# Local attention: three batches of distances and closeness held instead of two, gathers moved into the choice two batches on, the third FP4 input put between the last two gathers

## The diff under test

`near` and `weight` hold three batches. ScalarE scales the queries of batch 2 right after the roots of the query norms, TensorE makes the distances of batch 2 after the values and before the Hebbian product, and ScalarE copies them and takes their closeness before it copies the Hebbian product. In the loop the distances, copies and closeness of batch b + 3 stand where those of b + 2 stood. VectorE takes the query norms after the second group of batch 0 instead of the first, gathers batch b - 2 after the first group of the choice of batch b, multiplies a chunk by the queries right after its second gather, and ends with gather 6, the FP4 input of chunk 2, gather 7 and the last decode output.

```diff
--- before.py
+++ after.py
@@ -1489,15 +1489,16 @@
         q_T = D.take([TP])
         q_sq = D.take([TP])
         scaled = D.take([2, NH1, BATCH])
-        near = D.take([2, 16, WK])
-        weight_odd = D.take([16, WK])
+        near = D.take([3, 16, WK])
+        weight_more = D.take([2, 16 * WK])
         key_norm = D.take([2, P])
         query_norm = D.take([4, 2 * WK])
         sums = D.take([2, NCH])
         scratch3 = packs[3]
         left = packs[0][:, 2 + 384:2 + 384 + 16 * FOLD].rearrange("p (a b) -> p a b", a=16)
         left_all = scratch3[:, 2560:2560 + EXACT * WK].rearrange("p (a b) -> p a b", a=EXACT)
-        weight = (scratch3[:, 0:16 * WK].rearrange("p (a b) -> p a b", a=16), weight_odd)
+        weight = [a.rearrange("p (a b) -> p a b", a=16)
+                  for a in (scratch3[:, 0:16 * WK], weight_more[:, 0, :], weight_more[:, 1, :])]
         w_T = scratch3[:, 1536:1536 + 1024].rearrange("p (a b) -> p a b", a=2)
         ctx_T = hn[:, :, :].rearrange("p t c -> p (t c)")
         heb_T = h[:, :, :].rearrange("p t c -> p (t c)")
@@ -1555,7 +1556,7 @@
                     v.tensor_scalar(scaled[:, b, k, :], q_T[:, PAD + b * BATCH:PAD + (b + 1) * BATCH],
                                     hsel_2m[:, k:k + 1], None, ALU.mult).then_inc(sem("first_scaled"), 1)
             for b in range(NBT):
-                nb = near[:, b % 2, :, :]
+                nb = near[:, b % 3, :, :]
                 exact = EXACT if b == 0 else 0
 
                 def fold(g):
@@ -1590,7 +1591,9 @@
                             removed[i % 4] = counts["taken"]
                         if n == 12 and g < 3:
                             fold(g + 1)
-                    if b == 0 and g == 0:
+                    if g == 0 and b >= 2:
+                        gather(v, chain, b - 2)
+                    if b == 0 and g == 1:
                         v.wait_ge(sem("q_norm_ready"), NCH)
                         norms = ps[:, NORM_BANK * 512:NORM_BANK * 512 + T]
                         v.tensor_scalar(ctx_T[:, :], norms, 0.01, None, ALU.max).then_inc(sem("q_norm_held"), 1)
@@ -1600,7 +1603,7 @@
                 v.wait_ge(sem("top8_ready"), 64 * (b + 1))
                 v.wait_ge(sem("closeness_ready"), b + 1)
                 for i in range(16):
-                    o = weight[b % 2][:, i, :]
+                    o = weight[b % 3][:, i, :]
                     if i < exact:
                         v.scalar_tensor_tensor(o, left_all[:, i, :], 0.5 * GONE, o, ALU.is_lt, ALU.mult,
                                                accum_out=w_sum[:, i:i + 1]).then_inc(sem("tile_summed"), 1)
@@ -1613,19 +1616,14 @@
                     v.wait_ge(sem("weights_ready"), b)
                 v.reciprocal(w_inv[:, :], w_sum[:, :]).then_inc(sem("sums_ready"), 1)
                 window_out(v, chain, b)
-            for b in range(NBT, NBT + 2):
-                window_out(v, chain, b)
+            gather(v, chain, NBT - 2)
+            fp4_input(v, chain, NCH - 2)
+            gather(v, chain, NBT - 1)
+            window_out(v, chain, NBT + 1)
 
         def window_out(v, chain, b):
 
-
             c = (b - 4) // 2
-            if 1 <= b <= NBT:
-                gather(v, chain, b - 1)
-            if b % 2 == 0 and 0 <= c + 1 < NCH:
-                part = ctx_T[:, (c + 1) * CH:(c + 2) * CH]
-                v.tensor_tensor(part, part, q_T[:, PAD + (c + 1) * CH:PAD + (c + 2) * CH], ALU.mult)\
-                    .then_inc(sem("sparse_ready"), 1)
             if b % 2 == 0 and 0 <= c < NCH:
                 fp4_input(v, chain, c)
             c = (b - 3) // 2
@@ -1652,7 +1650,7 @@
             g.wait_ge(sem("heb_scaled"), 1)
             g.tensor_tensor(heb_T[:, :], heb_T[:, :], q_T[:, PAD:TP], ALU.mult).then_inc(sem("heb_in_ready"), 1)
             for b in range(NBT):
-                nb = weight[b % 2][:, :, :]
+                nb = weight[b % 3][:, :, :]
                 g.wait_ge(sem("sums_ready"), b + 1)
                 g.tensor_tensor(nb, nb, w_inv[:, :].unsqueeze(2).to_broadcast([P, 16, WK]), ALU.mult)\
                     .then_inc(sem("weights_ready"), 1)
@@ -1671,6 +1669,11 @@
                 v.scalar_tensor_tensor(dst, src[:, :, j, :], w("parity", j, j + 1), dst, ALU.mult, ALU.add)\
                     .then_inc(sem("contexts_used"), 1)
                 v.wait_ge(sem("contexts_used"), 2 * b + j + 1)
+            c = b // 2
+            if b % 2 == 1:
+                part = ctx_T[:, c * CH:(c + 1) * CH]
+                v.tensor_tensor(part, part, q_T[:, PAD + c * CH:PAD + (c + 1) * CH], ALU.mult)\
+                    .then_inc(sem("sparse_ready"), 1)
 
         def window_scalar(s, chain):
             s.wait_ge(sem("pack4_loaded"), 16)
@@ -1711,55 +1714,57 @@
             def copy_near(b):
                 for g in range(4):
                     s.wait_ge(sem("near_made"), 4 * b + g + 1)
-                    if b >= 2:
-                        s.wait_ge(sem("tile_summed"), 16 * (b - 1))
-                        s.wait_ge(sem("weights_turned"), 4 * (b - 2) + 4)
+                    if b >= 3:
+                        s.wait_ge(sem("tile_summed"), 16 * (b - 2))
+                        s.wait_ge(sem("weights_turned"), 4 * (b - 3) + 4)
                     tiles = slice(4 * g, 4 * g + 4)
-                    s.activation(near[:, b % 2, tiles, :].rearrange("p a b -> p (a b)"),
+                    s.activation(near[:, b % 3, tiles, :].rearrange("p a b -> p (a b)"),
                                  bank(g % 2, 4 * WK), ACT.Copy).then_inc(sem("near_copied"), 1)
-                    s.activation(weight[b % 2][:, tiles, :].rearrange("p a b -> p (a b)"),
+                    s.activation(weight[b % 3][:, tiles, :].rearrange("p a b -> p (a b)"),
                                  bank(g % 2, 4 * WK), ACT.Relu, scale=-1.0).then_inc(sem("gaps_copied"), 1)
 
             def closeness(b):
 
-                o = weight[b % 2][:, :, :].rearrange("p a b -> p (a b)")
+                o = weight[b % 3][:, :, :].rearrange("p a b -> p (a b)")
                 s.wait_ge(sem("gaps_copied"), 4 * (b + 1))
                 chain(s.activation(o, o, ACT.Sqrt, bias=eps8[:, :]))
                 s.activation(o, o, ACT.Exp, scale=-1.0).then_inc(sem("closeness_ready"), 1)
+
+            def scale_queries(b):
+
+                s.wait_ge(sem("near_made"), 4 * (b - 1))
+                for k in range(NH1):
+                    s.activation(scaled[:, b % 2, k, :], q_T[:, PAD + b * BATCH:PAD + (b + 1) * BATCH], ACT.Copy,
+                                 scale=hsel_2m[:, k:k + 1]).then_inc(sem("queries_scaled"), 1)
 
             copy_near(0)
             closeness(0)
             s.wait_ge(sem("q_norm_held"), 2)
             chain(s.activation(ctx_T[:, :], ctx_T[:, :], ACT.Ln))
             s.activation(ctx_T[:, :], ctx_T[:, :], ACT.Exp, scale=-0.5).then_inc(sem("q_norm_root"), 1)
+            scale_queries(2)
             copy_near(1)
             copy_values(range(FIRST_VALUES, NB // 4))
             closeness(1)
+            copy_near(2)
+            closeness(2)
 
             for c in range(NCH):
                 s.wait_ge(sem("heb_made"), c + 1)
                 i = s.activation(ctx_T[:, c * CH:(c + 1) * CH], bank(4 + c), ACT.Copy)
             i.then_inc(sem("heb_ready"), 1)
-
-            def scale_queries(b):
-
-                s.wait_ge(sem("near_made"), 4 * (b - 1))
-                for k in range(NH1):
-                    s.activation(scaled[:, b % 2, k, :], q_T[:, PAD + b * BATCH:PAD + (b + 1) * BATCH], ACT.Copy,
-                                 scale=hsel_2m[:, k:k + 1]).then_inc(sem("queries_scaled"), 1)
-
             for b in range(NBT):
-                if b + 2 < NBT:
-                    scale_queries(b + 2)
+                if b + 3 < NBT:
+                    scale_queries(b + 3)
                 for g in range(4):
                     k = 4 * b + g
                     s.wait_ge(sem("weights_turned"), k + 1)
                     if k >= 2:
                         s.wait_ge(sem("contexts_made"), k - 1)
                     s.activation(w_T[0:WK, k % 2, :], bank(2 + k % 2)[0:WK, :], ACT.Copy).then_inc(sem("w_T_ready"), 1)
-                if b + 2 < NBT:
-                    copy_near(b + 2)
-                    closeness(b + 2)
+                if b + 3 < NBT:
+                    copy_near(b + 3)
+                    closeness(b + 3)
 
         def window_tensor(pe):
             pe.wait_ge(sem("pack4_loaded"), 16)
@@ -1851,6 +1856,7 @@
             distances(1)
             pe.wait_ge(sem("q_norm_held"), 2)
             values(range(FIRST_VALUES, NB // 4))
+            distances(2)
             pe.wait_ge(sem("heb_in_ready"), 1)
             pe.wait_ge(sem("v_copied"), NB // 4)
             for c in range(NCH):
@@ -1866,7 +1872,7 @@
                     if k >= 2:
                         pe.wait_ge(sem("w_T_ready"), k - 1)
                     for i in range(4):
```

(6 more changed lines are left out.)

## The computation

```python
def _L1_attn_ref(x, encoder_query, encoder_value, ...):   # NH = 8 heads of 16, WIN = 64, K = 32
    q = relu(einsum('btd,nde->btne', x, encoder_query))
    v = relu(einsum('btd,nde->btne', x, encoder_value))
    ...                                                   # metric from the mean of q, a small MLP, softplus
    for h in range(NH):
        kw = q_h[:, idx, :]                               # the 64 latest positions of each query
        diff = kw - q_h[:, :, None, :]
        dist = sqrt((diff * diff * metric[:, h]).sum(-1) + 1e-08)
        dist = where(mask[None], dist, inf)
        neg, loc = top_k(-dist, 32)
        infl = exp(-topd)
        infl = infl / (infl.sum(-1, keepdims=True) + 1e-08)
        context = einsum('btk,btkd->btd', infl, nv)       # nv: the values of the chosen positions
        q_norm = norm(q_h)
        gate = (q_norm > 0.2)
        context = context + gate * 0.1 * ((q_h / maximum(q_norm, 1e-12)) @ (hebbian_U[h] @ hebbian_V[h]))
        outs.append(q_h * context)
    return stack(outs).reshape(...) @ decoder

x = x + ga * attention(h)
h = layernorm(x) * (1 + cb) + sb
x = x + gb * ffn(h)     # fp4_linear: rows quantised in blocks of 16, gate and up, silu(gate) * up, down
```

## Where the time went without the edit

| quantity | before |
|---|---|
| time, median of 3 runs (lowest to highest) | 1171.92 us (1170.76 to 1173.87) |
| profiled execution: time / span | 1172.01 us / 1170.2 us |
| granted TensorE clock, mean | 0.869 |
| busy: PE / DVE / ACT / POOL | 826.7 / 816.7 / 674.6 / 247.9 us |
| DVE busy of the stretch 884 to 955 us (71 us) | 56.3 us |
| DVE busy of the stretch 955 to 1075 us (120 us) | 114.3 us |
| reciprocal of the sums (L1614): first, last start | 859.1, 1070.2 us |
| gather (L1671), first start | 883.8 us |
| decode matmul (L1843), first start | 944.1 us |

### Profiler output for the unedited kernel

One profiled execution on the slowest core, in us unless ns is written; L12 is line 12 of the kernel. 1 busy time (PEld: TensorE's weight loads), 2 busy tenths in 40 slices (PEclk: granted clock), 3 DMA queues, 4 the chain that ended last, 5 costly groups with the idle time before them and its releaser, 6 DMA issues. The chain is left out here.

```text
span 1170.2 us, 17172 instructions
## 1 busy us (share of the span) xinstructions
PE 826.7 (71%) x6027; PEld 408.1 (35%) x6027; DVE 816.7 (70%) x2741; ACT 674.6 (58%) x1075; POOL 247.9 (21%) x147
## 2 busy tenths in 40 slices
PE   2755667767765168889899989997775666664574
PEld 1212232323223012222222226555654454543354
DVE  6789999999998343432323324544898788997897
ACT  6584545555446357899999993323664444442331
POOL 3136967576640000000000000001030010101000
PEclk7876998989897579999999999998997777775787
DMA  5000000000002652010000000000000000000000
GB/s 208 0 1 0 1 1 0 1 0 1 0 1 55 100 114 43 1 29 1 1 1 1 2 1 1 1 1 1 2 2 1 3 1 2 2 2 1 1 10 27
DMA packets 14120, 18.11 MB, mean 15 GB/s; under 512 B 1118, under 2 KB 12830, under 8 KB 13774
## 3 DMA queue, kind: packets, MB, share of 16 engines
q1 hardware_dynamic: 14030, 16.97, 6.3%
HBM read 12.47 MB, written 4.49 MB: 14 GB/s over the span
## 5 line engine op out<-in xcount | busy, mean ns | idle before, releaser
L1150 ACT ACTIVATE arena<-ps 128x1024 f32<-128x1024 f32 (+3 forms) x320 | 261.2, 921 | 33.3 <-PE ps L1199 29.3
L811 POOL TENSOR_TENSOR arena<-arena 128x1024 f32<-128x1024 f32 x64 | 152.1, 2377 | 81.8 <-DVE arena L454 61.6
L1199 PE MATMUL ps<-arena 128*32 128x512 f32 (+3 forms) x1280 | 154.2, 554 | 16.1 <-DVE arena L1003 11.9
L454 DVE TENSOR_TENSOR_SCAN arena<-ps,arena 128x512 f32<-128x512 f32 x128 | 155.0, 1252 | 0.5 <-ACT ps L567 0.4
L745 PE MATMUL ps<-arena,pack 128*128 128x512 f32 x256 | 129.6, 630 | 2.7 <-DVE arena L461 2.7
L1178 PE MATMUL ps<-arena 51*128 51x512 bf16 (+3 forms) x640 | 101.9, 359 | 38.4 <-ACT arena L1150 21.1
L1003 DVE TENSOR_TENSOR arena<-arena 128x256 f32<-128x256 f32 x128 | 52.2, 424 | 93.3 <-ACT arena L1150 80.5
L567 ACT ACTIVATE ps<-arena 128x512 f32<-128x512 f32 x128 | 87.0, 689 | 42.0 <-DVE arena L454 41.7
L732 PE MATMUL ps<-arena 96*128 96x512 bf16 x128 | 42.2, 412 | 93.6 <-DVE arena L461 82.2
L553 ACT ACTIVATE arena<-ps 128x512 f32<-128x512 f32 x64 | 38.2, 597 | 79.6 <-PE ps L732 79.6
L1178 PEld LDWEIGHTS ps<-arena 51*128 51x128 bf16 x640 | 25.9, 94 | 161.3 <-ACT arena L1150 140.0
(11 more groups left out here) (300 smaller groups left out, 1590.7 us busy)
## 6 DMA issues: line engine op xcount, KB each, us to landing
arena<-k_parts_dram SPq DMA_DIRECT2D x48, 64.0 KB
arena<-q_parts_dram SPq DMA_DIRECT2D x48, 64.0 KB
pack<-in_pack_dram SPq DMA_DIRECT2D x1, 1600.0 KB, 9.8
q_parts_dram<-arena SPq DMA_DIRECT2D x4, 384.0 KB, 4.5
k_parts_dram<-arena SPq DMA_DIRECT2D x4, 384.0 KB, 10.3
pack<-in_pack_dram SPq DMA_DIRECT2D x1, 1238.5 KB, 12.3
out_dram<-x SPq DMA_DIRECT2D x4, 256.0 KB, 2.3
pack<-in_pack_dram SPq DMA_DIRECT2D x1, 833.5 KB, 4.8
```

The costliest lines, as they stand in the source:

```text
L454: v.tensor_tensor_scan(states[:, it % 2, hf, :], bank(DECAY_BANK + hf), inflow[:, it % 2, hf * TC:(hf + 1) * TC], first, ALU.mult, ALU.add ...
L811: g.tensor_tensor(inflow[:, it % 2, :].rearrange("p (a t) -> p a t", a=2), du[:, :, c * TC:(c + 1) * TC], b_wide[:, it % 2, :].unsqueeze(1 ...
L1150: s.activation(probs[:, k % 4, :, q0:CH], b[:, :, q0:CH], ACT.Exp, scale=HD ** -0.5)\
L1199: i = pe.matmul(ps[32 * hh:32 * hh + VW, ACC_BANK * 512 + q0:(ACC_BANK + 1) * 512], vp[:, kt, at:at + VW], probs[:, (2 * n + hh // 2) % 4, ...
```

## Forecast, written ahead of the run

TensorE and ScalarE (30.1 us a batch) were taken to set the pace up to the first decode, VectorE afterwards. Late decode +16.5, last gather -7.5, last decode +2, small waits -2 gave +9 us: 1181 us, range 1171 to 1190.

## Measured

The edit cost 0.95% of the run time.

| | before | after |
|---|---|---|
| time, median of 6 runs (lowest to highest) | 1172.91 us (1170.76 to 1176.17) | 1184.31 us (1180.22 to 1188.11) |
| ratio to before, 95% interval | | 1.0095 (1.0070 to 1.0119) |
| profiled execution: time / span | 1172.01 / 1170.2 us | 1184.38 / 1182.6 us |
| granted TensorE clock, mean | 0.869 | 0.864 |
| busy: PE / DVE / ACT / POOL | 826.7 / 816.7 / 674.6 / 247.9 us | 826.7 / 826.2 / 674.7 / 248.4 us |

The kernel is slower by 11 us, 0.95%. Work and clock are nearly the same, but VectorE is 9.5 us longer busy with the same instructions.

The account below looks back on a forecast made before the run.

Parts of the forecast that it names:

- The sum: End of the attention: +16.5 late first decode, -7.5 last gather, +2 last decode, -2 small waits, together +9 us.
- The delay of the first contexts: ScalarE, batch 2 ahead of the first contexts: about 17 us, so they come near 900 us instead of 883.
- A period that does not shrink: TensorE and ScalarE loop, 30.1 us a batch: stays as long, so the first decode slips from 944 to about 960 us.
- The tail: VectorE at the attention's end: -7.5 us for the last gather's wait, +2 for the last decode, uncovered by FP4 input.
- the term of -2 us for small waits that would go behind batch 4: VectorE behind batch 4, where its own work binds it: small waits go, -2 us.
- The 4.3 us for the norms: VectorE's wait for the query norms, 4.3 us, offered back; VectorE 4 us earlier at first.
- The way to the other side: Third buffer absorbs the later contexts, waits of 29.8 us less some new ones return: about 1150 us; chance of faster 0.13.

## Review

### Why the prediction was right

The forecast was +9 us, slower; measured were +11 us (8 to 14). The main cause is the one it named: the distances and closeness of batch 2, put ahead of the Hebbian product and of the first contexts, start the whole loop of TensorE and ScalarE 16.1 us later. Up to the first decode that loop has a fixed period and does not make it up; behind it VectorE works without a wait until the tail, so it has no idle time to make it up in either. With only the order on these two engines put back, and all else of the change left, the kernel was 0.35% slower than before instead of 0.95%, and in the traces 13.2 of the 14.0 us were gone.

The sum was less exact than the number. In the traces its terms came to +16.7 (forecast +16.5), +1.4 (-2) and -4.1 (-5.5), which is +14.0 and not +9. That the medians differ by 11, nearer to the forecast, is in part luck.

**The delay of the first contexts was predicted as 17 us.** It is 16.1 (first copy of transposed weights at 66.8 us of the attention, 50.7 before). On ScalarE it is made of scaling, 3.2 us, copies of distances, 7.1 us (872.15 to 879.24 us in the trace after), closeness, 5.6 us (879.24 to 884.82), and 0.2 us because the norms come later, which the forecast took as 1. Of the 5.6 us of closeness two table loads take 1.28 us each. The Trainium skill, ScalarE: Activation LUTs, section "What ACT_TABLE_LOAD costs", gives about 1283 ns, and the trace agrees.

**A period that does not shrink was predicted,** and so a first decode 16.5 us later. The period is 30.6 us (30.1 before); the first decode is taken 16.7 us later. VectorE waits 13.4 us at the gather of batch 0, 6.6 us at that of batch 1 and 12.9 us for the decode. The third buffer gave it distances ahead of time, but what it needed next were contexts, from the same two engines.

**The tail was predicted as -7.5 us for the wait at the last gather and +2 us for the last decode.** The wait is gone, the decode costs 2.17 us, 0.3 us go to a wait for GpSimd's root and 1.0 us to a longer addition: from the sums of batch 7 to the FP4 stage 30.4 us instead of 34.5. With the tail alone changed in the kernel before, the trace ended that stage 4.3 us earlier. The whole time does not bear that out (ratio 1.0001, 0.9971 to 1.0031), and why stays open; the trace takes as long behind the stage as before.

**The step that failed: the term of -2 us for small waits that would go behind batch 4.** The waits did go (2.3, 1.1 and 1.2 us before). In their place instructions of VectorE stand still while GpSimd multiplies the weights by the reciprocal sums for 2.75 us. Four subtractions of the FP4 input took 3.5 us instead of 1.1, twice, and two additions to x 2.63 and 2.80 us instead of 1.79 (held before too, where 0.69 is their free time). From the first decode to the sums of batch 7 the time is 125.4 us, 124.0 before: +1.4 and not -2. The stretch has also taken in one gather, of 1.0 us, that stood ahead of the decode before. The last of these additions, in the kernel before and after:

```profile
1070.55 2.75 POOL L1657 TENSOR_TENSOR arena<-arena,w_inv 128x1536 f32<-128x1536 f32 x1 [31.56 <-DVE w_inv L1614]
1072.06 1.79 DVE L1638 TENSOR_TENSOR x<-x,h 128x512 f32<-128x512 f32 x1
```

```profile
1087.18 2.75 POOL L1655 TENSOR_TENSOR arena<-arena,w_inv 128x1536 f32<-128x1536 f32 x1 [32.21 <-DVE w_inv L1617]
1087.68 2.80 DVE L1636 TENSOR_TENSOR x<-x,h 128x512 f32<-128x512 f32 x1
```

With the multiplication cut to one tile of 16 in the kernel after, VectorE was busy 8.8 us less and the stage 6.4 us shorter. The Trainium skill, SBUF — State Buffer, section "SBUF: two separate sides", says of the ports that VectorE and GpSimd share: "The shared pair is an **exclusive lock**, not a bandwidth split". The trace agrees: the held instruction ends with GpSimd's (of four equal subtractions one took 2.83 us, another 0.25).

**The 4.3 us for the norms, counted as a head start for VectorE, came to 0.7** (sums of batch 0 done at 33.8 us instead of 34.5). The wait did go. But without it VectorE reaches the first sums while GpSimd still makes its two multiplications for the Hebbian product, and one of four equal instructions takes 4.58 us. Before, these multiplications met the choice, where one instruction took 1.48 us instead of 0.28. VectorE's and GpSimd's timelines of the kernel after:

```profile
848.93 0.25 DVE L1608 SCALAR_TENSOR_TENSOR pack<-pack 128x96 f32<-128x96 f32 x1
849.11 4.58 DVE L1608 SCALAR_TENSOR_TENSOR pack<-pack 128x96 f32<-128x96 f32 x1
...
848.96 4.61 POOL L1651 TENSOR_TENSOR h<-h,arena 128x2048 f32<-128x2048 f32 x1
```

It did not matter for the sum, since VectorE had to wait for the first contexts in any case.

**The way to the other side, the third buffer absorbing the later contexts, did not happen.** It needs a loop that can catch up. With VectorE's order put back and the early batch 2 kept, VectorE waited 42.3 us at gathers and the kernel took 1188.55 us, 1.7% more than before. In the traces that is 3.1 us more than with the whole change, and the tail alone accounts for it. Up to the sums of batch 7 gathering two batches late absorbed nothing on balance: 263.7 us against 262.7 with the old order. It put work of VectorE under GpSimd's multiplications, and with these cut to one tile it came to 259.4.

**What the rest of the change is worth stays open.** With two batches ahead again and one tile of 16 normalised the kernel took 1163.49 us against 1172.6, a ratio of 0.9929. But it leaves out part of the normalising, and the kernel before was not run with the same cut, by which it would probably gain too. No run tried to keep the normalising and move it out of VectorE's way.

### What to carry to other kernels

Before a ring of buffers is made deeper, look whether its maker ever waits for a free buffer. Here it did not: in the kernel before, ScalarE's copies of distances up to the first decode waited for TensorE's matmuls, not for VectorE. Filling the third buffer then cost 16.1 us ahead of the first contexts, and nothing paid it back. So count what the new prologue puts in front of the first thing that another engine waits for. And before a wait of VectorE is filled with work, look at what GpSimd does meanwhile: work moved into that time may be held until GpSimd has finished.

### What the runs showed of the hardware

- An instruction of VectorE that meets a TensorTensor of GpSimd can stand still until that one ends: a ScalarTensorTensor of 128x96 took 4.58 us instead of 0.26, a TensorScalar of 128x128 2.83 us instead of 0.25, an addition of 128x512 2.80 us instead of 0.69. The profile counts the time as busy, so busy time grew by 9.5 us with the same instructions. The kernel before has such instructions too: an addition of 1.79 us, twice, and a TensorTensor of 128x128 of 1.48 us instead of 0.28.
- Not all are held: max8 and match_replace ran at 0.22 us beside GpSimd's 2.75 us, as did the gather out of PSUM (two in 0.91 us) and the product of a PSUM operand with a weight (0.69 us).
- An exponential that followed a logarithm had a table load of its own of 1.28 us, in both kernels.
